# Layer 0: one attend group a row for four heads, two buffers for the transposed softmax, new orders

### What does this kernel compute?

```python
# layer 0, after a group norm gn(x) and a layer norm over everything
q, k, v = proj(wq), proj(wk), proj(wv)              # 4 heads of 64 channels
g = sigmoid(proj(wg_w) + wg_b)
bias = einsum('hc,bcij->bhij', wb, x)
scores = einsum('bhcij,bhcik->bhijk', q, k) / sqrt(64) + bias[:, :, None]
a = softmax(scores, axis=-1)                         # along a row, 256 x 256
o = g * einsum('bhijk,bhcik->bhcij', a, v)
x = x + einsum('oc,bcij->boij', wrep_w, o) + wrep_b
# layer 1: gated attention of 8 heads of 32 channels, along rows as well
```

### What was edited?

The attend products of the four heads become one group for each row instead of one for each pair of heads, with one semaphore, and it now stands ahead of the first score group of the next turn. The buffer of the transposed softmax is doubled (by the row's parity), so the copies into it wait for the attend of two rows before. All four engines get a new order of steps, and each runs one more row ahead at the start (AHEAD 5 instead of 4), as GpSimd now normalises up to row k + 5.

```diff
@@ -458,9 +458,10 @@
 
 
 
+
     UNROLL, TILE = 8, 2
     BUFS = UNROLL // TILE
-    AHEAD = 4
+    AHEAD = 5
     PAIRS = NH0 // 2
     with ExitStack() as ctx:
         sem = lambda name: ctx.enter_context(nc.semaphore(f"l0_{name}"))
@@ -475,7 +476,7 @@
         q = sb_pair("q", [P, 2, HC, W])
         kk_ = sb_pair("k", [P, 2, HC, W])
         probs = sb("probs", [P, NH0, KC, W])
-        probs_t = sb("probs_t", [P, NH0, KC, W])
+        probs_t = sb("probs_t", [P, 2, NH0, KC, W])
         v = sb("v", [P, 2, KC, HC * P])
         gate = sb("gate", [P, 2, HC, W])
         o = sb("o", [P, HC, W])
@@ -495,7 +496,7 @@
         s_mm = sems("s_mm", PAIRS)
         s_ready, exp_ready, inv_ready, p_ready, t_mm, t_ready = (sems(name, NH0) for name in (
             "s_ready", "exp_ready", "inv_ready", "p_ready", "t_mm", "t_ready"))
-        av_mm = sems("av_mm", PAIRS)
+        av_mm = sem("av_mm")
         o_ready, o_high, o_split, out_mm, y_ready, measured = (sem(name) for name in (
             "o_ready", "o_high", "o_split", "out_mm", "y_ready", "measured"))
         block = ctx.enter_context(nc.Block())
@@ -571,26 +572,23 @@
                     nc.gpsimd.tensor_tensor(low, whole, high.bitcast(F32), ALU.subtract).then_inc(xn_ready, 1)
 
             def row(t, k, has):
-                if has(2):
-                    normalise(t, k + 2, 4)
-                if has(3):
-                    normalise(t, k + 3, 0)
-                if has(2):
-                    normalise(t, k + 2, 5)
-                if has(0):
-                    divide(t, k, 3)
-                if has(3):
-                    normalise(t, k + 3, 1)
-                if has(0):
-                    divide(t, k, 2)
-                if has(3):
-                    normalise(t, k + 3, 2)
-                if has(1):
-                    divide(t, k + 1, 0)
-                if has(3):
-                    normalise(t, k + 3, 3)
-                if has(1):
-                    divide(t, k + 1, 1)
+                if has(1):
+                    divide(t, k + 1, 2)
+                    divide(t, k + 1, 3)
+                if has(4):
+                    normalise(t, k + 4, 2)
+                if has(5):
+                    normalise(t, k + 5, 0)
+                if has(4):
+                    normalise(t, k + 4, 3)
+                    normalise(t, k + 4, 4)
+                    normalise(t, k + 4, 5)
+                if has(2):
+                    divide(t, k + 2, 0)
+                if has(5):
+                    normalise(t, k + 5, 1)
+                if has(2):
+                    divide(t, k + 2, 1)
             rows(pool, row)
 
         @block.tensor
@@ -657,18 +655,19 @@
                         last = nc.tensor.transpose(b_t[h % 2][:, kc * W + qc * P:kc * W + (qc + 1) * P], probs[:, h, qc, kc * P:(kc + 1) * P], m.ident[:])
                 last.then_inc(t_mm[h], 1)
 
-            def attend(t, k, pair):
-                r = UNROLL * t + k
-                for j in range(2):
-                    pe.wait_ge(t_ready[2 * pair + j], r + 1)
+            def attend(t, k):
+                r = UNROLL * t + k
+                for h in range(NH0):
+                    pe.wait_ge(t_ready[h], r + 1)
                 pe.wait_ge(v_ready, r + 1)
                 wait(pe, o_ready, r)
-                for kc in range(KC):
-                    for j in range(2):
-                        h = 2 * pair + j
-                        last = nc.tensor.matmul(b_av[D0 * j:D0 * (j + 1), pair * W:(pair + 1) * W], v[:, k % 2, kc, h * D0:(h + 1) * D0],
-                                                probs_t[:, h, kc], start=kc == 0, stop=kc == KC - 1)
-                last.then_inc(av_mm[pair], 1)
+                for pair in range(PAIRS):
+                    for kc in range(KC):
+                        for j in range(2):
+                            h = 2 * pair + j
+                            last = nc.tensor.matmul(b_av[D0 * j:D0 * (j + 1), pair * W:(pair + 1) * W], v[:, k % 2, kc, h * D0:(h + 1) * D0],
+                                                    probs_t[:, k % 2, h, kc], start=kc == 0, stop=kc == KC - 1)
+                last.then_inc(av_mm, 1)
 
             def project_out(t, k):
                 r = UNROLL * t + k
@@ -679,30 +678,30 @@
                 last.then_inc(out_mm, 1)
 
             def row(t, k, has):
-                if has(0):
-                    attend(t, k, 1)
+                if has(2):
+                    scores(t, k + 2, 0)
+                if has(1):
+                    transposes(t, k + 1, 0)
+                if has(2):
+                    gates(t, k + 2)
                 if has(1):
                     transposes(t, k + 1, 1)
-                if has(2):
-                    scores(t, k + 2, 0)
-                    gates(t, k + 2)
                 if has(3):
                     queries(t, k + 3)
                 if has(1):
-                    attend(t, k + 1, 0)
-                if has(2):
-                    scores(t, k + 2, 1)
-                if has(1):
-                    transposes(t, k + 1, 3)
                     transposes(t, k + 1, 2)
                 if has(3):
                     keys(t, k + 3)
+                if has(1):
+                    transposes(t, k + 1, 3)
+                if has(2):
+                    scores(t, k + 2, 1)
                 if has(0):
                     project_out(t, k)
                 if has(3):
                     values(t, k + 3)
-                if has(2):
-                    transposes(t, k + 2, 0)
+                if has(1):
+                    attend(t, k + 1)
             rows(pe, row)
 
         @block.scalar
@@ -737,7 +736,7 @@
             def values_out(t, k):
                 r = UNROLL * t + k
                 act.wait_ge(v_mm, r + 1)
-                wait(act, av_mm[1], r - 1)
+                wait(act, av_mm, r - 1)
                 nc.scalar.activation(v[:, k % 2], b_qv[:].rearrange("p (h c) -> p h c", h=2), ACT.Copy).then_inc(v_ready, 1)
 
             def gates_out(t, k):
@@ -751,29 +750,30 @@
             def transposed_out(t, k, h):
                 r = UNROLL * t + k
                 act.wait_ge(t_mm[h], r + 1)
-                wait(act, av_mm[h // 2], r)
-                nc.scalar.activation(probs_t[:, h], b_t[h % 2][:].rearrange("p (a c) -> p a c", a=KC), ACT.Copy).then_inc(t_ready[h], 1)
+                wait(act, av_mm, r - 1)
+                nc.scalar.activation(probs_t[:, k % 2, h], b_t[h % 2][:].rearrange("p (a c) -> p a c", a=KC), ACT.Copy).then_inc(t_ready[h], 1)
 
             def row(t, k, has):
+                if has(2):
+                    values_out(t, k + 2)
+                if has(1):
+                    transposed_out(t, k + 1, 0)
+                if has(2):
+                    gates_out(t, k + 2)
                 if has(0):
                     output_high(t, k)
-                if has(2):
-                    gates_out(t, k + 2)
                 if has(3):
                     queries_high(t, k + 3)
+                if has(1):
+                    transposed_out(t, k + 1, 2)
                 if has(2):
                     exponents(t, k + 2, 0)
-                    exponents(t, k + 2, 1)
-                if has(1):
-                    transposed_out(t, k + 1, 2)
                 if has(3):
                     keys_high(t, k + 3)
                 if has(2):
+                    exponents(t, k + 2, 1)
                     exponents(t, k + 2, 2)
                     exponents(t, k + 2, 3)
-                    transposed_out(t, k + 2, 0)
-                if has(3):
-                    values_out(t, k + 3)
             rows(act, row)
 
         @block.vector
@@ -806,13 +806,13 @@
             def transposed_out(t, k, h):
                 r = UNROLL * t + k
                 dve.wait_ge(t_mm[h], r + 1)
-                wait(dve, av_mm[h // 2], r)
-                nc.vector.tensor_copy(probs_t[:, h], b_t[h % 2][:].rearrange("p (a c) -> p a c", a=KC)).then_inc(t_ready[h], 1)
+                wait(dve, av_mm, r - 1)
+                nc.vector.tensor_copy(probs_t[:, k % 2, h], b_t[h % 2][:].rearrange("p (a c) -> p a c", a=KC)).then_inc(t_ready[h], 1)
 
             def gated(t, k):
 
                 r = UNROLL * t + k
-                dve.wait_ge(av_mm[1], r + 1)
+                dve.wait_ge(av_mm, r + 1)
                 dve.wait_ge(g_ready, r + 1)
                 wait(dve, o_split, r)
                 nc.vector.scalar_tensor_tensor(out=o[:], in0=gate[:, k % 2], scalar=1.0, in1=b_av[:].rearrange("p (a c) -> p a c", a=HC),
@@ -848,31 +848,32 @@
                 last.then_inc(measured, 1)
 
             def row(t, k, has):
-                if has(1):
-                    inverse(t, k + 1, 2)
                 if has(0):
                     gated(t, k)
+                if has(2):
+                    biased(t, k + 2, 0)
                 if has(1):
                     inverse(t, k + 1, 3)
                     transposed_out(t, k + 1, 1)
```

(15 more changed lines are left out.)

### What does the profiler show before the change?

How to read it: one execution, slowest core, us unless ns; L and a number is a source line. 1 busy time by engine, 2 the same in 40 slices (tenths; PEclk the granted TensorE clock), 3 DMA queues, 4 the chain that set the end, 5 groups by cost and what they waited for, 6 DMA issues and landing times. The chain is left out here.

```text
span 5017.9 us, 150143 instructions
## 1 busy us (share of the span) xinstructions
PE 4723.5 (94%) x44087; PEld 3884.7 (77%) x44087; DVE 4034.1 (80%) x12779; ACT 3555.3 (71%) x11216; POOL 3462.1 (69%) x5926
## 2 busy tenths in 40 slices
PE   4663999999999999999999969999999999999999
PEld 2332888888888888888888858888888888888887
DVE  4445888888888888888888878888888888888887
ACT  2222888888888888888888846666666666666665
POOL 2333888888888888888888836666666666666665
PEclk8776999999999999999999979999999999999999
DMA  8994111111111111111111101111111111111111
GB/s 330 357 353 156 52 59 50 59 50 59 50 59 50 59 51 58 53 56 56 53 58 50 58 29 39 50 50 50 50 50 50 50 50 50 50 50 50 50 51 43
DMA packets 237329, 382.52 MB, mean 76 GB/s; under 512 B 18756, under 2 KB 156616, under 8 KB 224968
## 3 DMA queue, kind: packets, MB, share of 16 engines
q1 hardware_dynamic: 237256, 381.63, 22.7%
HBM read 309.21 MB, written 72.35 MB: 76 GB/s over the span
## 5 line engine op out<-in xcount | busy, mean ns | idle before, releaser
L1301 POOL TENSOR_SCALAR l_probs<-l_probs,l_inv 128x256 f32<-128x256 f32 x2048 | 943.6, 478 | 738.4 <-DVE l_inv L1206 732.8
L1125 ACT ACTIVATE l_probs<-bank,l_neg_max 128x256 f32<-128x256 f32 x2048 | 948.9, 482 | 487.0 <-DVE l_neg_max L1200 487.0
L544 POOL TENSOR_SCALAR l_probs<-l_probs,l_inv 128x256 f32<-128x256 f32 x2048 | 975.0, 489 | 414.0 <-DVE l_inv L796 414.0
L715 ACT ACTIVATE l_probs<-l_probs,l_neg_max 128x256 f32<-128x256 f32 x2048 | 1011.4, 504 | 0.8 <-DVE l_neg_max L788 0.8
L788 DVE CUSTOM_DVE_ANT_0 l_probs<-bank,bias 128x256 f32<-128x256 f32 x2048 | 746.9, 421 | 275.5 <-PE bank L657 204.1
L1200 DVE TENSOR_REDUCE l_neg_max<-bank 128x2 f32<-128x512 f32 x1024 | 647.1, 684 | 93.4 <-PE bank L1034 93.4
L1213 DVE TENSOR_TENSOR l_probs_t<-bank,bias 128x512 f32<-128x512 f32 x1024 | 674.7, 683 | 36.7 <-PE bank L1044 17.3
L657 PE MATMUL bank<-ident,l_probs 128*128 128x128 f32 x4096 | 601.1, 279 | 1.4 <-POOL l_probs L544 1.1
L669 PE MATMUL bank<-l_probs_t,l_v 128*64 128x256 f32 x4096 | 555.0, 392 | 1.5 <-DVE l_probs_t L810 0.9
L657 PEld LDWEIGHTS bank<-ident,l_probs 128*128 128x128 f32 x4096 | 442.6, 141 | 135.3 <-issue 98.3
L1044 PE MATMUL bank<-ident,l_probs 128*128 128x128 f32 x4096 | 531.7, 273 | 3.4 <-DVE l_probs_t L1213 1.7
(11 more groups left out here) (193 smaller groups left out, 14057.4 us busy)
## 6 DMA issues: line engine op xcount, KB each, us to landing
fp_x<-in_x_dram SPq DMA_DIRECT2D x32, 1024.0 KB, 6.9
fp_ln_w<-in_L_conv_ln_w_dram SPq DMA_DIRECT2D x32, 1024.0 KB, 8.9
fp_ln_b<-in_L_conv_ln_b_dram SPq DMA_DIRECT2D x32, 1024.0 KB, 10.2
fp_pair<-in_L_conv_pair_repr_dram SPq DMA_DIRECT2D x32, 1024.0 KB, 12.0
l_x<-in_x_dram SPq DMA_DIRECT2D x128, 256.0 KB, 2.9
l_ln_w<-in_L_conv_ln_w_dram SPq DMA_DIRECT2D x128, 256.0 KB, 3.4
l_ln_b<-in_L_conv_ln_b_dram SPq DMA_DIRECT2D x128, 256.0 KB, 3.5
x<-l_y SPq DMA_DIRECT2D x128, 256.0 KB, 2.0
```

Of the source, the lines that this page charges most:

```text
L544: last = nc.gpsimd.tensor_scalar(probs[:, h, c], probs[:, h, c], inv[:, h, c:c + 1], 1.0, ALU.mult, ALU.mult)
L715: last = nc.scalar.activation(probs[:, h, c], probs[:, h, c], ACT.Exp, bias=neg_max[:, h, c:c + 1], scale=-1.0, accum_out=total[:, h, c:c ...
L1125: last = nc.scalar.activation(probs[:, h, c], b_s[h % 4][:, c * W:(c + 1) * W], ACT.Exp, bias=neg_max[:, h, c:c + 1], accum_out=total[:, h ...
L1301: last = nc.gpsimd.tensor_scalar(probs[:, h, c], probs[:, h, c], inv[:, h, c:c + 1], 1.0, ALU.mult, ALU.mult)
```

### How long did it take before?

| | |
|---|---|
| time, median of 3 | 5018.24 us (5018.1 to 5019.6) |
| the profiled execution | 5019.72 us, its span 5017.9 us |
| busy over the span: PE, DVE, ACT, POOL | 94%, 80%, 71%, 69% |
| one row of layer 0, from an attend group at 1500.54 us to the same of the next row at 1510.14 us | 9.60 us |
| TensorE's order in that row, starts in us | attend (pair 0) 1500.54, scores (pair 1) 1501.55, transposes of heads 3 and 2 1502.46, keys 1503.31, output 1504.10, values 1504.80, transposes of head 0 1505.50, attend (pair 1) 1506.03, transposes of head 1 1507.04, scores (pair 0) 1507.63, gates 1508.53, queries 1509.35 |

### What was expected?

TensorE was taken to bound layer 0: -0.35 + 0.16 + 0.06 = -0.13 us a row, over 256 rows about -33 us, prologue perhaps 1 back, so 5018 - 32 = 4986 us, range 4950 to 5020.

### Faster or slower?

Faster: a run takes 1.4% less time than it did.

The changed kernel takes 4950.11 us (median of 4, 4946.79 to 4953.47) against 5018.17 us for the kernel before (median of 4): 68 us less, ratio 0.9861 with a 95% interval of 0.9848 to 0.9875. The forecast was 32 us less.

A forecast was written before the change was run, and what follows sets the result against it.

The forecast's parts named there:

- TensorE is the limit: Layer 0: TensorE is busy 500.00 of 500 us, so a row's 9.60 us shrinks only by what TensorE spends less.
- Only neighbours change, and borders cost; merging the attends saves 0.29 us a row: TensorE, layer 0: same matmul count; removing one attend group's borders saves up to 0.35 us a row, 0.06 kept before scores.
- "Adds 0.16" for two more steps from transposes to a projection: TensorE, layer 0: three such steps instead of one, each costing 0.08 us at the first key matmul, add 0.16 a row.
- TensorE stays fed: Layer 0: the tightest loop found, through VectorE and back to the scores, takes 8.9 us against 9.5, so it holds.
- a loop through VectorE grown to 9.8 us: Strongest way to the other side: semaphore delays and stretched VectorE work add 0.2 us a row, 5069 us; chance of slower 0.13.
- The second buffer takes away a wait: Transposed softmax: a second buffer removes the copies' wait for the attend of the row before; no size given.
- The prologue of about 1 us: Start of the kernel: the prologue, one row longer, gives back perhaps 1 us of the gain.

### Why the gain was twice the forecast

**The main cause.** TensorE bounds layer 0, and it lost time wherever the shape in which its array is used changed between neighbouring groups: attend uses 64 columns of the array, scores 64 of its rows, all else the full array. Two runs price such a change at 0.12 and 0.18 us. With the attend of the changed kernel split in two again, one change more a row, it took 4981.33 us; with the one attend group moved away from the scores, again one change more, 4997.05 us; the changed kernel takes 4950.11. The change lowers the count from seven to five a row, the row went from 9.60 to 9.34 us, and 256 rows at 0.26 us make up the measured 68 us.

The Trainium skill, page "TensorEngine Tiling (Array Packing)", section Key Properties, says that changing the tiling mode drains TensorE. The traces fit this: at every such step the weight load starts with its matmul, where between full-array projections it runs about 0.12 us ahead.

**TensorE is the limit: right.** It is busy for 500.00 of 500 us before and after, at a granted clock of 1.00.

**Only neighbours change, and borders cost; merging the attends saves 0.29 us a row: right.** The forecast took 0.43 us as the time of four transposes and 0.09 as the overhang of an attend group, and got 0.35, less 0.06 kept for transposes ahead of scores. Measured the same way it is 0.30 (0.10 and 0.16 at the transposes, 0.14 at attend, less 0.10). The attend group's overhang, what it takes beyond its work, is 0.14 (eight more attends in the same group cost 1.88 - 1.01 = 0.87 us), not 0.09, which had been guessed from durations; but four transposes ahead of scores keep 0.10 (0.53 - 0.43), not 0.06. The two errors nearly cancel, which is luck. The forecast did not say what about a border costs; the runs put it on the change of shape.

**"Adds 0.16" for two more steps from transposes to a projection: this step failed.** The price of 0.08 us was read only behind the step, where the second projection matmul comes 0.20 instead of 0.12 us after the first. That much is right: a projection group right behind transposes takes 0.79 to 0.80 us for 0.70, and by two such groups more the projections grew by 0.19 us a row (one group behind scores and one ahead of attend there were before and after). What the forecast put at nothing is the other side of the step. The first projection matmul comes early: four transposes are 0.107 us apart, which makes 0.43, but between two projection groups they take only 0.36 and 0.35 us up to the projection. The two groups that now stand there give back 0.15 us (0.07 + 0.08). So two more such steps cost 0.04 us a row net and not 0.16; the 0.12 between them is nearly all of the 0.13 by which the forecast (0.13 us a row) missed the measured 0.26. This rests on the starts of the groups. Two kernels with one such step less, the transposes of two heads back beside each other, ran into new waits and took 4971.54 and 4963.30 us.

**TensorE stays fed: right, and it is what the new orders are for.** With the attends merged in the old orders the kernel took 5073.97 us, because the second score group then waited 0.29 us a row for VectorE to add the bias to the first; the attend of pair 0 had been the filler between the score groups. The new orders put 4.05 us of transposes and projections between them. The forecast's danger, a loop through VectorE grown to 9.8 us, did not come: with a row at 9.34 us the trace shows no wait of TensorE from 600 to 2600 us.

**The second buffer takes away a wait: wrong, and not part of the sum.** With one buffer in the changed kernel the time was 4950.44 us, the same. In the new order the wait was already met.

**The prologue of about 1 us: not seen.** From the end of the statistics to layer 0's first projection it is 26.0 us after (453.25 to 479.25) and 26.0 before (451.16 to 477.13), and from there to the first output projection 26.5 after and 27.9 before.

What stays open: the kinds of changes have different prices (0.12 and 0.18 us in the two runs), and none was measured apart from its neighbours; and no kernel has one step from transposes to a projection less without a new wait.

### What carries over to other kernels?

When TensorE is busy all the time, do not stop there: cut its timeline from start to start at each change of array shape or of kind, and compare a group's time with the same matmuls in the middle of a run. Price a border on both of its sides: here the projections behind transposes took 0.09 us more, and the transposes ahead of them 0.07 less. Order groups so that those with a special shape stand beside each other; but before merging two groups check what the moved one was filling, as the same merge was 57 us slower in the old orders and part of a 68 us gain in the new.

### What did the runs show of the hardware that was not expected?

- A busy share of 100% hid 0.26 us of 9.60 in every row; matmuls in a fixed stretch (4478 against 4606 in 500 us) show it, the busy time does not.
- A matmul whose semaphore comes just before its turn can lose more than the delay of its start. In one row read, GpSimd's division ended at 1506.03 us, the fifth of eight transposes was due at about 1506.05 and started at 1506.08 together with its weight load, and the group came out 0.07 us longer than expected. That the late load is the reason is not shown.
- Float32 transposes of 128 by 128 follow each other every 0.107 us (four in 0.60 us, the last taking 0.28), nearly as slowly as fp32r matmuls with twice the streamed columns (256, 0.12 us).
